# A partition shuffle on VectorE for the second rotation product, in batches 1 to 3 of softmax attention

## The chip, the cores and the metric

One core of one Trainium2 chip runs the whole kernel as one program. The metric is the device time of an execution in microseconds (us); lower is better. TensorE (PE) multiplies, VectorE (DVE) and ScalarE (ACT) work element by element and read its results from PSUM, GpSimd (POOL) works in SBUF alone, SyncE (SP) issues most transfers.

## The reference

Four batches of 1024 tokens with 128 channels go through six layers: mix, softmax attention, mix, expert layer, linear attention, expert layer. The change is in the rotation of softmax attention's queries and keys (16 heads of 8 channels):

```python
def apply_rotary(x, cos, sin):
    x1 = x[..., ::2]
    x2 = x[..., 1::2]
    x_rot = jnp.stack((-x2, x1), axis=-1).reshape(x.shape)
    return x * cos + x_rot * sin
...
qkv = x @ qkv_w.T + qkv_b
...
q = apply_rotary(q, cos, sin)
k = apply_rotary(k, cos, sin)
attn = jnp.einsum('bhqd,bhkd->bhqk', q, k) * scale
attn = jax.nn.softmax(attn, axis=-1)
out = jnp.einsum('bhqk,bhkd->bhqd', attn, v)
```

Each channel needs its neighbour's value: channel 2j that of 2j+1 and the other way round. The sign lies in the sine table.

## The kernel before

Softmax attention runs in 256 steps, 64 for each batch (`A_STEPS`: batch, half of the queries, group of four heads, tile of 128 keys). In step n TensorE makes the scores (L964) in three alternating pairs of PSUM banks, ScalarE takes two exponentials of 128x1024 (L1242), and TensorE multiplies the probabilities of step n-2 with the values (L979) into bank 6.

Everything else of the stage is side work, which `plan_attention` lays out ahead of time as a list of pieces for each step. `turn_of` takes a piece each from the first two of the waiting lists, and of these at most one that is a product. A product in two parts (`PRODUCT`, then `SAME_BANK`) fills two steps. On TensorE the side product of a step stands between its scores and its weighted sums; each other engine walks through the same lists in order. All side products of the stage use one PSUM bank, `AUX`, bank 7, so each waits until VectorE or ScalarE has emptied it after the one before.

The side work for a batch b from 1 to 3 (`attention_queries`, `attention_values`, `attention_maxima`) prepares it while an earlier one is attended to: normalise (`norm`), transpose (`xt`), four rotations (query halves 0 and 1, key halves 0 and 1), `split` and `norms` of each, `bound`, `max`, and the value products `val`. Channels lie on partitions in an order in which a channel and its neighbour are 8 apart (`PAIRS`). A rotation i is, before the change:

- two products `rot`, which 0 and 1 (L873), each in two parts of 256 columns: the weights, and the same weights with neighbours swapped;
- for each, on VectorE, bias added and multiplied with the cosine or sine table, from PSUM into `t_cos` or `t_sin` (L1074), which frees `AUX`. It first waits until GpSimd has added the rotation before (`a_roped`);
- on GpSimd `t_cos + t_sin` into `roped` (L1280).

`split` on VectorE squares `roped` (L1081), for keys sums it (L1083), and cuts it into three bf16 parts (L1097, L1098, L1100), which SP writes out and later loads as rows of `stack`. `norms` is a product on the squares (L883) with a maximum taken from PSUM by VectorE (L1104); it uses `AUX` too. `bound` is a chain of short VectorE operations with a product inside (L904), `max` ends with a transpose (L913), after which SP stores and loads the row shifts.

Between these pieces stand those of the second mix layer: `mt` (transpose, copied from `AUX` by VectorE at L789), `mx` (two multiplications on VectorE, L795 and L796), `mk`, `mr`, `mv` (products) and others, two groups of tokens at a time, and behind them the routing and scatters for the expert layer. `div`, `turn`, `proj` finish a half of a batch.

The work of batch b = 2 or 3 is started by the planner once that of b-1 is through and step 64(b-1) - `BATCH_AHEAD` is reached. `max` of a batch may not be listed before the scores of the batch two before it have been made (an assertion of the planner), as both use one `stack` buffer. The preparation of batch 0 lies ahead of the stage, in `plan_start`.

Of the kernel before, what the change touches and what calls it, by code (L numbers as in the profile page):

```python
# [17 lines left out]
ALU = mybir.AluOpType  # L18
# [4 lines left out]
BATCH, SEQ, DIM = 4, 1024, 128  # L23
# [3 lines left out]
BANK = 512  # L27
# [31 lines left out]
PAIRS = HEADS // 2  # L59
# [14 lines left out]
GROUP_PAIRS, PV_STEPS, STRIP = HEAD_GROUPS // SUBS, SUBS * TPB, SUBS * VW  # L74
A_STEPS = [(b, half, group, kt) for b in range(BATCH) for half in range(HALVES) for group in range(HEAD_GROUPS)
           for kt in range(TPB)]
STEPS_PER_BATCH, BATCH_AHEAD = len(A_STEPS) // BATCH, 32

L_LAG, L_START, NQ, NS, NST = HEAD_GROUPS, 1, 3, 8, 3
L_STEPS = [(g, c, gr) for g in range(GROUPS) for c in range(TPG) for gr in range(HEAD_GROUPS)]  # L80
# [25 lines left out]

def attention_queries(b):

    yield OTHER, ("norm", b, 0)
    for half in range(HALVES):
        yield PRODUCT, ("xt", b, half)

    def rotate(i):
        for which in range(2):
            yield PRODUCT, ("rot", b, i, which, 0)
            yield SAME_BANK, ("rot", b, i, which, 1)

    yield from rotate(0)  # L120
    for i in range(4):
        if i < 3:
            yield from rotate(i + 1)
        yield OTHER, ("split", b, i)
        yield PRODUCT, ("norms", b, i)
# [127 lines left out]
def plan_start(k):  # L253

    k.start = [("x_stats", 0), ("x_stats", 1), ("factors", 0, TPB), ("weights",), ("mn", 0), ("mn", 1), ("mt", 0), ("mt", 1),
               ("x_stats", 2), ("x_stats", 3), ("mk", 0), ("mr", 0), ("mk", 1), ("mr", 1), ("mv", 0), ("mv", 1), ("ms", 0), ("ms", 1),
               ("factors", 0, 2 * TPB)]
    side = [(kind, g) for kinds in (("mn",), ("mt",), ("mk", "mr"), ("mv",), ("ms",)) for g in (2, 3) for kind in kinds]
    later = [("x_stats", g) for g in range(4, GROUPS)]
    for _, piece in attention_queries(0):  # L260
        k.start.append(piece)
        if piece[0] == "norms" and later:
            k.start.append(later.pop(0))
        elif piece[0] == "split":
            k.start.append(side.pop(0))
    bound, shift = [piece for _, piece in attention_maxima(0)]
    k.start += [bound] + side[:2] + [piece for _, piece in attention_values(0)] + [shift] + side[2:]
    k.start += [("factors", TPB, TILES)]
    ring = 0
    for piece in k.start:  # L270
        if piece[0] in MIX_BANKS:
            k.banks.fill((piece[0], 0, piece[1]), MIX_BANKS.index(piece[0]) + 4 * (piece[1] == 1))
        elif key := bank_key(piece):
            k.banks.fill(key, 4 + ring % 4)
            ring += 1
    k.banks.end("start")


def plan_attention(k):

    k.true_after = {}
    works, k.a_plan, k.a_sums = [], [], []
    begin = {0: [list(attention_queries(1)) + list(attention_maxima(1))]}
    for b in range(2, BATCH):
        mixed = ("factors", b * TPB, (b + 1) * TPB)
# [5 lines left out]
    for n in range(len(A_STEPS) + A_LAG):  # L291
# [6 lines left out]
        if b < BATCH and n >= STEPS_PER_BATCH * (b - 1) - BATCH_AHEAD and {("max", b - 1), ("val", b - 1, 1, 1), ("factors", b * TPB, (b + 1) * TPB)} <= done:  # L298
            begin.setdefault(n + 1, []).append(list(attention_queries(b)) + list(attention_maxima(b)))
            next_batch += 1  # L300
# [44 lines left out]
def bank_key(piece):  # L345

    if piece[0] == "rot":
        return piece[:4] if piece[4] == 0 else None
    if piece[0] == "val":
        return piece[:3] if piece[3] == 0 else None  # L350
    if piece[0] in MIX_BANKS:
        return (piece[0], 1, piece[1])
    if piece[0] in ("xt", "norms", "bound", "max", "div", "turn", "proj"):
        return piece
    if piece[0] in ("lxt", "lz", "lv", "lkt", "lstate", "ldiv", "lturn", "lproj", "rext", "rscore", "rcount"):
        return piece
    return None
# [694 lines left out]
def dve_attention_side(V, k):  # L1052
    d, bias = k.attn, k.const["attn_b"]

    def side(piece):
        kind, b = piece[0], piece[1] if len(piece) > 1 else None
        bank, n = k.use.get(bank_key(piece), (None, None))
        if kind == "norm":
            dve_normalise(V, k, HALVES * b + piece[2], d.xn[:, :, :], k.a_xn)
        elif kind == "xt":  # L1060
            half = piece[2]
# [4 lines left out]
        elif kind == "rot" and piece[4]:  # L1066
            _, _, i, which, _ = piece
            qk, half = divmod(i, HALVES)
            bank, n = k.use[piece[:4]]
            V.wait_ge(k.full[bank], n + 1)  # L1070
            if 4 * b + i:
                V.wait_ge(k.a_roped, 4 * b + i)
            table, out = ((k.cos, d.t_cos), (k.sin, d.t_sin))[which]
            V.scalar_tensor_tensor(out[:, :], k.ps[:, bank, :], bias[:, 2 * qk + which:2 * qk + which + 1],  # L1074
                                   table[:, half * BANK:(half + 1) * BANK], ALU.add,
                                   ALU.mult).then_inc(k.free[bank], 1)
        elif kind == "split":
            i = piece[2]
            s = i % 2
# [21 lines left out]
        elif kind == "norms":  # L1101
            i = piece[2]
            V.wait_ge(k.full[bank], n + 1)
            V.tensor_reduce(d.longest[:, i:i + 1], k.ps[:, bank, :], AX_X, ALU.max).then_inc(k.free[bank], 1)  # L1104
        elif kind == "val" and piece[3]:
            half = piece[2]
            bank, n = k.use[piece[:3]]
# [14 lines left out]
        elif kind == "div":  # L1122
            _, _, groups, half = piece
            V.wait_ge(k.full[bank], n + 1)
            got = k.ps[:, bank, :].rearrange("p (t j c) -> p t j c", t=TPG, j=HPG)
            for sub in range(SUBS):
                instruction = V.reciprocal(d.inv[:, groups, sub, :, :], got[:, :, :, sub * VW + HD])
            dve_then(V, k, instruction)
            for sub in range(SUBS):
                group = SUBS * groups + sub  # L1130
                instruction = V.tensor_tensor(
                    d.heads_out[:, half, :, group * 32:(group + 1) * 32].rearrange("p t (j d) -> p t j d", d=HD),
                    got[:, :, :, sub * VW:sub * VW + HD], d.inv[:, groups, sub, :, :, None].broadcast_to([P, TPG, HPG, HD]), ALU.mult)
# [135 lines left out]
def pool_attention_side(G, k):  # L1269
    d = k.attn  # L1270

    def side(piece):
        kind, b = piece[0], piece[1] if len(piece) > 1 else None
        if kind == "rot" and piece[3] == piece[4] == 1:
            i = piece[2]
            bank, n = k.use[piece[:4]]
            G.wait_ge(k.free[bank], n + 1)
            if 4 * b + i >= 2:
                G.wait_ge(k.a_parts, 4 * b + i - 1)
            G.tensor_tensor(d.roped[:, i % 2, :], d.t_cos[:, :], d.t_sin[:, :], ALU.add).then_inc(k.a_roped, 1)  # L1280
        elif kind == "proj":
            g = HALVES * b + piece[2]
            bank, n = k.use[piece]
            G.wait_ge(k.free[bank], n + 1)
            xg = k.x[:, g * TPG:(g + 1) * TPG, :]
            bias = k.const["attn_rows"][:, 1, :][:, None, :].broadcast_to([P, TPG, DIM])
            G.tensor_tensor(xg, xg, bias, ALU.add).then_inc(k.a_added, 1)

    return side
# [1057 lines left out]
def macaron_kernel(nc, t):  # L2347
    k = Kernel()
    with ExitStack() as ctx:
# [3 lines left out]
        def signal(name):  # L2353
            return ctx.enter_context(nc.semaphore(name))

        def signals(name, count):
            return [signal(f"{name}{i}") for i in range(count)]
# [23 lines left out]
        with ExitStack() as late:  # L2381
# [21 lines left out]
            signal("mix_" + n) for n in ("xn", "act", "added", "zero", "weights", "relu", "diff", "inputs"))  # L2403
        k.a_zeroed, k.a_filled, k.a_xn, k.a_square, k.a_kof, k.a_shift, k.a_sums_out, k.a_exp, k.a_score, k.a_pv = (
            signal("a_" + n) for n in ("zeroed", "filled", "xn", "square", "kof", "shift", "sums_out", "exp", "score", "pv"))
        k.a_pv_zero, k.a_roped, k.a_parts, k.a_max_out, k.a_max_in, k.a_added, k.a_blank = (
            signal("a_" + n) for n in ("pv_zero", "roped", "parts", "max_out", "max_in", "added", "blank"))
        k.a_stack_in, k.a_parts_out = signals("a_stack_in", 2), signals("a_parts_out", 2)
        k.true_scored, k.true_reduced = signal("true_scored"), signal("true_reduced")
        k.true_laid = signal("true_laid")  # L2410
# [170 lines left out]
```

## Time and profile before

| | us |
|---|---|
| median of 3 runs | 1373.04 |
| lowest and highest | 1365.27, 1373.5 |
| profiled execution | 1369.4 |
| span of the profiled execution | 1367.4 |

The span goes from the first to the last instruction; 2.0 us of the execution lie around it. In the rows below, times are microseconds unless marked ns; PEld is the weight load of TensorE; L1242 is a line of the kernel; `out<-in` are the kernel's own names, where one buffer can serve several uses (`room`, `moe_xr`, `moe_gathered` hold attention's and the mix's intermediate tiles); a bracket at the end of a timeline row is the engine's idle time before it and what ended it. Rows of a timeline merge neighbours of the same kind (x2, x8).

### The profile page before, as it was taken

To read this page: it belongs to the slowest core of one execution; us is meant where nothing else is said; L and a number is where in the kernel's file an instruction comes from. 1 tells how busy PE (TensorE), PEld (TensorE's weight loads), DVE (VectorE), ACT (ScalarE), POOL (GpSimd) and SP (SyncE) were. 2 spreads that over 40 slices of the span, in tenths; PEclk is the share of its full clock that TensorE was granted. 3 is DMA by queue.
4 is the path that set the end of the run, shared out by engine and by line. 5 is a ranking of instruction groups with operands and counts; after the bars stand their busy time and mean duration, and the time that the engine had idled before them with its cause. 6 is when DMAs were issued, how large, how long until landed. Compare 5 with 4: busy or idle time off the path is not lost.

```text
span 1367.4 us, 20961 instructions
## 1 busy us (share of the span) xinstructions
PE 1096.7 (80%) x7616; PEld 512.7 (37%) x7616; DVE 654.1 (48%) x2066; ACT 809.2 (59%) x1164; POOL 373.9 (27%) x376
## 2 busy tenths in 40 slices
PE   3459899989989999999889399488778777898930
PEld 2332222222222321222256266244445444565620
DVE  5743545374454340433255055667666644633432
ACT  4328778787888899989744165444443322555510
POOL 2101111111101102332003623244431254253265
PEclk8569989999999999999999799789976868999975
DMA  4450440450038302000013223000000011233332
GB/s 137 64 87 12 70 71 12 59 80 2 1 53 154 95 3 95 34 16 26 13 39 89 85 77 83 18 21 20 19 17 1 12 33 40 58 112 88 114 91 68
DMA packets 83412, 74.07 MB, mean 54 GB/s; under 512 B 11249, under 2 KB 77681, under 8 KB 82417
## 3 DMA queue, kind: packets, MB, share of 16 engines
q1 hardware_dynamic: 73824, 55.06, 18.5%
q0 software_dynamic: 8192, 16.79, 4.0%
q8 instruction: 66, 1.08, 0.3%
q10 hardware_dynamic: 1296, 0.86, 0.2%
q14 instruction: 34, 0.27, 0.1%
HBM read 39.26 MB, written 33.42 MB: 53 GB/s over the span
## 4 chain that ended last, share of the span: by engine, by line
PE 54%; DVE 19%; ACT 11%; issue 4%; POOL 4%; DMA 2%; POOLq 0%; SPq 0%; DVEq 0%; ACTq 0%
PE ps L979 11%; PE ps L1651 9%; ACT attn_probs L1242 9%; PE ps L964 6%; PE ps L1677 4%; PE ps L582 3%; POOL moe_back L1596 3%; PE ps L873 2%; PE ps L1954 2%; PE ps L1663 2%; PE ps L1402 1%; DVE lin_scores L2083 1%; PE ps L1641 1%; POOL slots L1586 1%; DVE moe_xr L1097 1%
## 5 line engine op out<-in xcount | busy, mean ns | idle before, releaser
L1242 ACT ACTIVATE attn_probs<-ps 128x1024 f32<-128x1024 f32 x512 | 486.2, 1080 | 94.2 <-PE ps L964 94.1
L979 PE MATMUL ps<-attn_probs,attn_v 128*18 128x512 f32 x2048 | 276.5, 613 | 1.9 <-DVE room L1209 1.3
L964 PE MATMUL ps<-stack 50*128 50x512 bf16 x1024 | 168.0, 392 | 16.9 <-DMA stack<-row_maxima 10.8
L1586 POOL DMA_INDIRECT slots<-moe_xr,moe_slot x128 | 125.9, 984 | 193.5 <-ACT attn_probs L1242 78.7
L1596 POOL DMA_INDIRECT moe_back<-results,moe_slot x128 | 123.3, 963 | 134.6 <-PE ps L1641 101.9
L1651 PE MATMUL ps<-stack,lin_scores 128*128 x312 | 155.3, 621 | 0.0
L964 PEld LDWEIGHTS ps<-stack 50*128 50x128 bf16 x1024 | 34.3, 94 | 256.0 <-ACT attn_probs L1242 228.4
L1752 ACT ACTIVATE lin_scores<-ps 128x256 f32<-128x256 f32 x156 | 59.6, 384 | 117.3 <-PE ps L1651 117.2
L1725 DVE TENSOR_TENSOR lin_scores<-ps,lin_scores 128x256 f32<-128x256 f32 x156 | 59.1, 420 | 113.2 <-ACT lin_scores L1752 113.1
L1677 PE MATMUL ps<-stack,lin_scores 128*128 x624 | 84.4, 278 | 4.8 <-ACT lin_heads_out L1765 4.8
L1677 PEld LDWEIGHTS ps<-stack,lin_scores 128*128 128x128 f32 x624 | 76.8, 193 | 6.5 <-issue 6.5
L1280 POOL TENSOR_TENSOR room<-room 128x512 f32<-128x512 f32 x16 | 24.5, 1532 | 191.3 <-DVE room L1074 191.3
L1651 PEld LDWEIGHTS ps<-stack,lin_scores 128*128 128x128 f32 x312 | 56.0, 200 | 40.2 <-issue 40.2
L2083 DVE TENSOR_TENSOR lin_scores<-ps,c_causal 128x512 f32<-128x512 f32 x64 | 41.1, 684 | 53.7 <-PE ps L1954 53.7
L1718 DVE TENSOR_SCALAR lin_scores<-ps,c_norm_scale 128x256 f32<-128x256 f32 x80 | 37.9, 474 | 55.9 <-PE ps L1641 55.7
L979 PEld LDWEIGHTS ps<-attn_probs,attn_v 128*18 128x18 f32 x2048 | 34.9, 96 | 73.3 <-issue 50.0
L1074 DVE SCALAR_TENSOR_TENSOR room<-ps,c_attn_b,moe_xr 128x512 f32<-128x512 f32 x32 | 23.7, 748 | 79.9 <-PE ps L873 78.5
L1641 PE MATMUL ps<-c_ident,moe_gathered 128*128 128x128 f32 x156 | 33.0, 294 | 32.1 <-DMA moe_gathered<-slots 22.6
L2153 ACT ACTIVATE lin_scores<-ps 128x512 f32<-128x512 f32 x64 | 34.7, 594 | 40.4 <-PE ps L1954 40.4
L1663 PEld LDWEIGHTS ps<-c_ident,lin_scores 128*128 128x128 f32 x312 | 38.7, 142 | 37.5 <-issue 35.0
L1758 ACT ACTIVATE lin_scores<-ps 128x512 f32<-128x512 f32 x80 | 46.6, 583 | 6.7 <-PE ps L1663 3.8
L873 PE MATMUL ps<-room,c_qk_w 128*128 128x256 f32 x128 | 47.5, 478 | 1.9 <-DVE attn_longest L1104 1.9
(236 smaller groups left out, 1577.3 us busy)
## 6 DMA issues: line engine op xcount, KB each, us to landing
stack<-qk_parts SPq DMA_DIRECT2D x48, 256.0 KB, 9.1
moe_gathered<-slots SPq DMA_DIRECT2D x76, 128.0 KB, 2.3
results<-lin_heads_out SPq DMA_DIRECT2D x76, 128.0 KB, 1.8
slots<-zeros SPq DMA_DIRECT2D x2, 2496.0 KB, 14.8
qk_parts<-moe_xr SPq DMA_DIRECT2D x32, 128.0 KB, 5.0
qk_parts<-moe_xr SPq DMA_DIRECT2D x16, 192.0 KB, 2.8
stack<-in_expert_w SPq DMA_DIRECT2D x1, 3072.0 KB, 10.5
x<-in_x SPq DMA_DIRECT2D x8, 256.0 KB, 8.2
```

The source lines that it names most:

```text
L873: instruction = T.matmul(k.ps[:, bank, cols], w[:, 2 * qk + which, :], d.xt[:, half * BANK:(half + 1) * BANK][:, cols], start=True, stop=True)
L964: instruction = T.matmul(k.ps[:, SCORE_BANKS[i % 3][s], :], d.stack[b % 2][rows, 1, pair, kt * P:(kt + 1) * P], d.stack[b % 2][rows, 0, pa ...
L979: instruction = T.matmul(k.ps[32 * j:32 * j + STRIP, PV_BANK, :], d.v[:, b % 2, kt, first:first + STRIP], d.probs[:, n % A_PROBS, j * BANK ...
L1242: A.activation(d.probs[:, n % A_PROBS, 2 * e * BANK:2 * (e + 1) * BANK], k.ps[:, banks[0]:banks[1] + 1, :].rearrange("p a n -> p (a n)"), ...
L1586: G.indirect_dma_start(out=k.dram["slots"][half], out_offset=bass.IndirectOffsetOnAxis(ap=d.slot[:, s, at, c:c + 1], axis=0), in_=d.xr[:, ...
L1596: G.indirect_dma_start(out=k.back[:, at % RING, c, :], out_offset=None, in_=k.dram["results"][half], in_offset=bass.IndirectOffsetOnAxis(a ...
L1651: T.matmul(k.ps[:, bank, :], d.gt[:, u % NB, i, :], w[:, bass.ds(offset[u, i], 2 * HIDDEN)], start=True, stop=True).then_inc(k.full[bank], 1)
L1663: instruction = T.transpose(k.ps[:, bank, at:at + P], d.h[:, u % NB, i, c * P:(c + 1) * P], k.ident[:, :])
L1677: instruction = T.matmul(k.ps[:, bank, i * DIM:(i + 1) * DIM], d.ht[:, u % NB, i, c * P:(c + 1) * P], w[:, 2 * HIDDEN + c * DIM:][:, bass. ...
L1725: V.tensor_tensor(d.h[:, u % NB, i, :], k.ps[:, bank, 0:HIDDEN], d.silu[:, u % NB, i, :], ALU.mult).then_inc(k.free[bank], 1)
L1752: A.activation(d.silu[:, u % NB, i, :], k.ps[:, bank, HIDDEN:2 * HIDDEN], ACT_FN.Silu).then_inc(k.e_silu, 1)
L2083: V.tensor_tensor(d.scores[:, m % NS, :].rearrange("p (j t) -> p j t", j=HPG), k.ps[:, bank, :].rearrange("p (j t) -> p j t", j=HPG), caus ...
```

## The change

For batches 1 to 3 (`SWAPPED`) the second product of each rotation is left out. VectorE multiplies the cosine part from PSUM as before, then shuffles the same bank into `t_sin`: in each block of 32 partitions, row i takes row i XOR 8. The shuffle frees `AUX`. VectorE waits for its own shuffle and then adds the neighbour's bias and multiplies with the sine table in place, from SBUF. GpSimd's addition waits for a new semaphore, `a_sine`, set by that multiplication. Batch 0 stays as it was. `BATCH_AHEAD` falls from 32 to 18.

```diff
-STEPS_PER_BATCH, BATCH_AHEAD = len(A_STEPS) // BATCH, 32
+STEPS_PER_BATCH, BATCH_AHEAD = len(A_STEPS) // BATCH, 18
...
+SWAPPED = (2, 1, 1, 1)
+NEIGHBOUR = [i ^ PAIRS for i in range(32)]
...
     def rotate(i):
-        for which in range(2):
+        for which in range(SWAPPED[b]):
             yield PRODUCT, ("rot", b, i, which, 0)
             yield SAME_BANK, ("rot", b, i, which, 1)
...
-            V.scalar_tensor_tensor(out[:, :], k.ps[:, bank, :], bias[:, 2 * qk + which:2 * qk + which + 1],
-                                   table[:, half * BANK:(half + 1) * BANK], ALU.add,
-                                   ALU.mult).then_inc(k.free[bank], 1)
+            instruction = V.scalar_tensor_tensor(out[:, :], k.ps[:, bank, :], bias[:, 2 * qk + which:2 * qk + which + 1],
+                                                 table[:, half * BANK:(half + 1) * BANK], ALU.add, ALU.mult)
+            if SWAPPED[b] == 2:
+                instruction.then_inc(k.free[bank], 1)
+                return
+            V.stream_shuffle(d.t_sin[:, :], k.ps[:, bank, :], NEIGHBOUR).then_inc(k.free[bank], 1)
+            V.wait_ge(k.free[bank], n + 1)
+            V.scalar_tensor_tensor(d.t_sin[:, :], d.t_sin[:, :], bias[:, 2 * qk + 1:2 * qk + 2],
+                                   k.sin[:, half * BANK:(half + 1) * BANK], ALU.add, ALU.mult).then_inc(k.a_sine, 1)
...
-        if kind == "rot" and piece[3] == piece[4] == 1:
+        if kind == "rot" and piece[3] == SWAPPED[b] - 1 and piece[4]:
...
-            G.wait_ge(k.free[bank], n + 1)
+            if SWAPPED[b] == 2:
+                G.wait_ge(k.free[bank], n + 1)
+            else:
+                G.wait_ge(k.a_sine, 4 * sum(one == 1 for one in SWAPPED[:b]) + i + 1)
```

## Rows read from the trace of the kernel before

**Rows 1.** The page: span, busy time by engine, TensorE's granted clock in 40 slices.

```profile
span 1367.4 us, 20961 instructions
PE 1096.7 (80%) x7616; PEld 512.7 (37%) x7616; DVE 654.1 (48%) x2066; ACT 809.2 (59%) x1164; POOL 373.9 (27%) x376
PEclk8569989999999999999999799789976868999975
```

**Rows 2.** The page's groups: busy us, mean ns | idle before, releaser.

```profile
L1242 ACT ACTIVATE attn_probs<-ps 128x1024 f32<-128x1024 f32 x512 | 486.2, 1080 | 94.2 <-PE ps L964 94.1
L1074 DVE SCALAR_TENSOR_TENSOR room<-ps,c_attn_b,moe_xr 128x512 f32<-128x512 f32 x32 | 23.7, 748 | 79.9 <-PE ps L873 78.5
L1280 POOL TENSOR_TENSOR room<-room 128x512 f32<-128x512 f32 x16 | 24.5, 1532 | 191.3 <-DVE room L1074 191.3
```

**Rows 3.** The timeline, one rotation step of batch 3: start, length, what.

```profile
358.53 1.94 ACT L1242 ACTIVATE attn_probs<-ps 128x1024 f32<-128x1024 f32 x2 [0.21 <-PE ps L964]
...
358.63 0.70 PE L873 MATMUL ps<-room,c_qk_w 128*128 128x256 f32 x2
...
359.26 1.05 PE L979 MATMUL ps<-attn_probs,attn_v 128*18 128x512 f32 x8
...
360.68 1.94 ACT L1242 ACTIVATE attn_probs<-ps 128x1024 f32<-128x1024 f32 x2 [0.21 <-PE ps L964]
...
361.52 0.75 DVE L1074 SCALAR_TENSOR_TENSOR room<-ps,c_attn_b,moe_xr 128x512 f32<-128x512 f32 x1 [3.55 <-PE ps L873]
```

**Rows 4.** The chain that ended last, 510 to 545 us: start, length, what.

```profile
510.39 33.93 ACT attn_probs L1242 x37
```

**Rows 5.** The timeline, batch 1 around the first `split`.

```profile
128.08 0.75 DVE L1074 SCALAR_TENSOR_TENSOR room<-ps,c_attn_b,moe_xr 128x512 f32<-128x512 f32 x1 [3.55 <-PE ps L873]
...
128.91 1.66 POOL L1280 TENSOR_TENSOR room<-room 128x512 f32<-128x512 f32 x1 [7.18 <-DVE room L1074]
...
129.34 1.51 DVE L1097 CAST moe_xr<-room 128x512 bf16<-128x512 f32 x1
...
131.49 1.94 ACT L1242 ACTIVATE attn_probs<-ps 128x1024 f32<-128x1024 f32 x2 [0.17 <-PE ps L964]
131.61 0.43 DVE L1097 CAST moe_xr<-room 128x512 bf16<-128x512 f32 x1
...
133.14 0.69 DVE L789 COPY mix_xt<-ps 128x512 f32<-128x512 f32 x1
...
133.88 0.39 PE L883 MATMUL ps<-room,same_head_bf 128*128 128x512 bf16 x1 [2.21 <-DVE mix_xt L789]
...
134.20 1.54 PE L979 MATMUL ps<-attn_probs,attn_v 128*18 128x512 f32 x8
...
136.32 1.94 ACT L1242 ACTIVATE attn_probs<-ps 128x1024 f32<-128x1024 f32 x2 [2.89 <-PE ps L964]
```

**Rows 6.** Waits of TensorE, 95 to 440 us (total, times, longest), and one in the timeline.

```profile
PE ps L883 <- DVE mix_xt L789: 8.8, 4, 2.2
PE ps L904 <- DVE attn_by_head L1168: 6.7, 3, 3.4
...
410.09 0.41 PE L904 MATMUL ps<-attn_by_head,ones_f 128*128 128x32 f32 x2 [3.42 <-DVE attn_by_head L1168]
```

**Rows 7.** The timeline, batch 3: the rotation's product after the first `norms`.

```profile
375.93 0.70 PE L873 MATMUL ps<-room,c_qk_w 128*128 128x256 f32 x2 [0.96 <-DVE attn_longest L1104]
```

**Rows 8.** The timeline, batch 1: two multiplications on VectorE in a row.

```profile
140.82 0.74 DVE L795 SCALAR_TENSOR_TENSOR room<-room,c_mus,mix_xt 128x512 f32<-128x512 f32 x1
...
141.48 0.74 DVE L796 SCALAR_TENSOR_TENSOR mix_mixed_r<-room,c_mus,mix_xt 128x512 f32<-128x512 f32 x1
```

**Rows 9.** Busy time by stretch: PE, PEld, DVE, ACT, POOL, then granted clock, DMA.

```profile
112.00:129.00 17.00, 17.00 (x114) 4.29 (x112) 3.18 (x5) 15.33 (x16) 1.36 (x2) 1.00 0.00 1
129.00:140.00 11.00, 8.79 (x53) 2.17 (x49) 7.10 (x13) 6.68 (x8) 2.61 (x2) 0.84 0.15 36
...
370.00:410.00 40.00, 34.71 (x241) 7.83 (x240) 25.42 (x49) 35.27 (x38) 4.97 (x3) 1.00 0.26 45
405.00:416.00 11.00, 7.58 (x48) 1.89 (x51) 6.86 (x25) 6.64 (x8) 0.00 (x0) 0.84 1.00 120
```

More of the change, by code:

```diff
@@ L2405, in macaron_kernel @@
             signal("a_" + n) for n in ("zeroed", "filled", "xn", "square", "kof", "shift", "sums_out", "exp", "score", "pv"))
-        k.a_pv_zero, k.a_roped, k.a_parts, k.a_max_out, k.a_max_in, k.a_added, k.a_blank = (
-            signal("a_" + n) for n in ("pv_zero", "roped", "parts", "max_out", "max_in", "added", "blank"))
+        k.a_pv_zero, k.a_sine, k.a_roped, k.a_parts, k.a_max_out, k.a_max_in, k.a_added, k.a_blank = (
+            signal("a_" + n) for n in ("pv_zero", "sine", "roped", "parts", "max_out", "max_in", "added", "blank"))
         k.a_stack_in, k.a_parts_out = signals("a_stack_in", 2), signals("a_parts_out", 2)
```

## The prediction

> **What bounds the kernel now.** The page comes first: the span is 1367.4 us, TensorE is busy for 80% of it, ScalarE for 59%, VectorE for 48% [rows 1]. The groups of the page then say which stage the change is in: the exponentials of softmax attention (L1242) are 512 pieces, 486 us; the 32 multiplications of the rotation on VectorE (L1074) are 0.75 us each, the 16 additions on GpSimd (L1280) about 1.5 us [rows 2]. All of the change lies in the first half of that stage.
>
> The third view is the timeline of a step. One step of the planner is two exponentials on ScalarE; on TensorE it is the scores, at most one side product, then the weighted sums. With a rotation piece in it, the exponentials of one step start at 358.53 and of the next at 360.68: 2.15 us. ScalarE works for 1.94 of it by the merged row (two pieces overlap at their ends) and then waits 0.21 for the scores, which stand on TensorE behind 0.70 us of rotation product and 1.05 of weighted sums [rows 3]. So TensorE sets such a step. The chain of waits shows the other kind: from 510.4 us it stays on ScalarE for 37 exponentials in 33.93 us, 0.917 each, so 1.83 a step [rows 4]. Without a side product, ScalarE sets the step.
>
> The fourth thing to see is who makes TensorE stand still. After the last piece of a rotation (batch 1, step 14) VectorE has one multiplication left (128.08), then the seven operations of `split`, then the copy of a mix transpose (133.14). The `norms` product of step 16 needs the one side bank AUX, which that copy frees: TensorE idles 2.21 us until 133.88, and the exponentials of steps 16 and 17 start 4.83 us apart (131.49, 136.32) [rows 5]. The list of waits has four such waits, 8.8 us in all, and three of `bound` on VectorE, 6.7 us, one of them 3.42 us (batch 3, 410.09) [rows 6]. In batch 3, where no mix stands between, a rotation's product waits 0.96 us for the reduction of the `norms` before it [rows 7]. So VectorE, at 48%, is the bound wherever a `split` is near.
>
> **The change part by part.** *Products removed.* Each rotation has two `rot` products of two pieces; twelve rotations (batches 1 to 3) lose one each, 24 pieces. The planner gives a step one product at most, so 24 steps fall from 2.15 to 1.83 us [rows 3, 4]: 24 x 0.32 = 7.7 us gained. It can't be more: in a step without product, ScalarE is the floor.
>
> *Work added on VectorE.* The sine multiplication stays one instruction per rotation but reads a shuffled copy; new is the shuffle, 128x512 f32 from PSUM. No row shows a shuffle. Below, the quickest row of 512 columns is a cast, 0.43 us; above, the slowest is GpSimd's addition, 1.66 us; the nearest is the copy of the same shape from PSUM on the same engine, 0.69 us [rows 5]. I take 0.69. The Trainium skill (VectorE: DVE Perf Modes, section Rules for kernel authors) gives about 2400 ns for a shuffle of 2048 columns whatever the permutation; scaled straight to 512 columns that is an estimate of 0.60 us, and the sum would be 0.8 us lower.
>
> What counts is where this work stands. Before, one multiplication followed a rotation's last product; now cosine, shuffle and sine follow it. In a row VectorE starts these 0.66 apart (140.82 to 141.48) [rows 8], so 0.66 + 0.69 = 1.35 us more stand ahead of everything queued behind on VectorE: `split`, the mix's copies, the reductions that free AUX. The new wait of VectorE on its own semaphore adds under 0.1. GpSimd's addition waits for the sine instead of the bank; nothing behind it on GpSimd is due sooner.
>
> *The order.* Followed, the planner's rules give for batches 1 and 2: rotations 0 and 1, `split` 0 with a mix transpose, `norms` 0, rotation 2, `split` 1 with a mix transpose, `norms` 1, rotation 3, `split` 2 (next to `div` or a mix product), `norms` 2, `split` 3, `norms` 3. Between two `norms` lie two pieces instead of four, so VectorE has 4.3 us less to catch up. TensorE waits behind the longer queue at `norms` 0, at `norms` 1 and once in the run of `split` 2 to `norms` 3: three places in each of two batches. In batch 3 it is rotation 2, rotation 3 and the end (`norms` 3 and the `div` that now follows it): three more. Nine places x 1.35 = 12.2 us. At `norms` 1 of batches 1 and 2 the mix's two multiplications (0.66 and 0.67 apart) now come just ahead as well [rows 8]; but the cast that today waits for GpSimd's addition (1.51 us against 0.43) then comes after it [rows 5]: 1.33 - 1.08 = 0.25, twice, 0.5 us. Together 12.7 us lost.
>
> *The later start.* `BATCH_AHEAD` 18 lets batch 2 begin at step 47 (44 now) and batch 3 at 111 (97 now). `bound` and `max` of batch 3 move from steps 129 and 130 to about 138 and 139, behind the value products, when VectorE has no `split` left. The three `bound` waits are 6.7 us with 3.42 in batch 3 [rows 6]; the other two average 1.6, so this one gives back about 1.8 us. What else moves: SP's writes of the parts and its loads of the stack, all due by step 192 for batch 3, some 50 steps off; the zeroing of the slots behind them on SP; and the mix and routing pieces with GpSimd's 32 scatters, two steps later, with the last at step 238 of 258. The stage's remaining exponentials hide all of it; if they did not, it would be two steps, 3.7 us.
>
> *The clock.* After the 2.21 us wait the weighted sums take 1.54 us and not 1.05 [rows 3, 5], and the granted clock over 129 to 140 us is 0.84 against 1.00 before it and 1.00 over 370 to 410 us, where the waits are 0.96; after the 3.42 us wait it is 0.84 again [rows 9]. 11 us x 0.16 = 1.76 us of TensorE's time per spell at 1.2 GHz. Waits of 0.96 + 1.35 = 2.3 us in batch 3 reach the length that brought a spell: two new ones, and the one at `bound` goes: +1.8 us net.
>
> *Sum.* -7.7 + 12.7 - 1.8 + 1.8 = +5.0 us. The profiled execution took 1369.4 us (span 1367.4 and 2.0 around it), so 1374.4, **1374 us**. The median of the runs shown is 1373.04, 3.6 above that execution; the forecast is in the terms of the latter.
>
> **The rivals.** *VectorE's queue hides it (A).* In the even stretches VectorE idles 3.55 us before a multiplication [rows 3], TensorE runs ahead in steps that ScalarE sets, and there are more of these now. If no place shows, only the gain stays: -7.7 - 1.8 = -9.5, 1360 us. Against it: TensorE already waits on VectorE in every `norms` with a mix beside it [rows 6].
>
> *The clock takes more (B), slower.* If each of the nine longer waits brings a spell of its own or lengthens one, eight more x 1.76 = 14 us: 1388 us. It decides from five more spells on (1374.4 + 8.8 = 1383.2, 1% above 1369.4). For it: both waits read with clocks above two microseconds had one [rows 9]. Against it: six of the nine waits exist already and have paid. By the Trainium skill (TensorE: Matmul & The Clock Gate, Part 1: The HAM clock gate) throttled is the default state and activity releases it, so longer idling speaks for this rival; the trace agrees in direction with 0.84 after the wait.
>
> *The shuffle is dear (C), slower.* At 1.66 us, the upper bound, each of the nine places costs 0.97 more: +8.7, 1383 us, just at 1%.
>
> That the products don't go away can be left out: the piece list is shortened by name, and partitions 8 apart lie in one block of 32.
>
> **How the numbers follow.** Forecast 0.63, its own range 1368 to 1381 (nine places may be seven or twelve, 1.35 each, and one spell either way); A 0.18; B 0.10; C 0.09. One per cent, 13.7 us, is about what a measurement of this kernel tells from no change. Faster by that needs A with two spells fewer: 0.03. Slower: B and a third of C, 0.13. Within: 0.84. The range 1361 to 1387 takes the forecast, the upper half of A, most of B and C.
>
> **What would show it.** Steps that lost a piece at 1.83 us; a shuffle row near 0.69 us; `norms` waits of 3.5 us where 2.2 stand now; rotation waits of 2.3 us in batch 3; `bound` of batch 3 under 2 us; more slices of PEclk under 9 between 95 and 440 us. Waits unchanged would mean A; a lower mean clock with the same waits, B; a shuffle over 1 us, C. I am wrong most easily in the count of places.

## The result and the profile after

The changed kernel takes 1385.56 us (median of 10 runs, 1383.18 to 1389.95) where the kernel before takes 1369.06 (10 runs, 1365.27 to 1375.38): ratio 1.0119, 95% interval 1.0098 to 1.0140. That is 16.5 us slower, over 1%. The forecast was 1374, 5.0 us slower and within 1%; its own range ended at 1381, the wide one at 1387.

The page of the profile after; these rows answer to [rows 1, 2]. The span is 17.9 us longer than before's 1367.4.

```profile
span 1385.3 us, 20864 instructions
PE 1090.5 (79%) x7568; PEld 505.9 (37%) x7568; DVE 664.7 (48%) x2090; ACT 806.3 (58%) x1164; POOL 372.6 (27%) x376
PEclk8669899899999999999999889788977679899975
L1252 ACT ACTIVATE attn_probs<-ps 128x1024 f32<-128x1024 f32 x512 | 483.6, 1095 | 116.0 <-PE ps L968 115.8
L1293 POOL TENSOR_TENSOR room<-room 128x512 f32<-128x512 f32 x16 | 24.6, 1539 | 187.2 <-DVE room L1085 159.9
```

TensorE has 6.2 us less work, ScalarE's exponentials take what they took, VectorE has 10.6 us more. Yet ScalarE waits 116.0 us for the scores where it waited 94.2: the time is lost in softmax attention, in TensorE's waits.

The stretch with the preparation of batches 1 to 3, by stretch as in [rows 9], from 95 us up to the exponentials beside the same mix product of batch 3; first the kernel before, then the changed one.

```profile
95.00:440.35 345.35, 317.38 (x2112) 90.61 (x2108) 166.78 (x436) 277.48 (x292) 44.51 (x35) 0.94 0.30 48
```

```profile
95.00:463.46 368.46, 315.39 (x2090) 86.33 (x2089) 176.38 (x460) 278.37 (x296) 44.60 (x35) 0.92 0.29 48
```

It is 23.1 us longer. The product stands two steps later in the changed plan, 3.7 us by [rows 4], so some 19.4 us are lost here, 0.6 of them because the stage's first scores start 0.6 us later: all of the span's difference. VectorE works 9.6 us more, of which the twelve shuffles are 8.7. The granted clock is 0.92 in place of 0.94.

What the shuffle costs, from the instructions of its line in the changed kernel (min, median, max in ns, first and last start):

```profile
L1083 DVE LOAD_MASK_SELECT room<-ps x12: 13/14/15, 116.4 to 417.0; - x12
L1083 DVE STREAM_SHUFFLE room<-ps x12: 720/725/731, 116.4 to 417.0; 128x512 f32<-128x512 f32 x12
```

Who makes TensorE wait, 95 to 455 us (total us, times, longest), the list that answers to [rows 6]. The row left out behind the first is a transfer that the stage's first scores wait for, 11.1 us; the kernel before has it too, 10.8 us, just ahead of its window.

```profile
PE ps L887 <- DVE mix_xt L793: 16.7, 4, 4.8
...
PE ps L983 <- DVE room L1219: 8.1, 4, 3.5
PE ps L887 <- DVE moe_gathered L804: 5.0, 2, 3.1
PE ps L586 <- DVE moe_gathered L575: 4.9, 2, 2.5
PE ps L877 <- DVE attn_longest L1114: 4.8, 2, 2.4
PE ps L908 <- DVE attn_by_head L1178: 2.4, 3, 1.1
PE ps L887 <- DVE room L1091: 2.0, 2, 1.5
```

The same list before, from which [rows 6] has the first two rows, goes on so:

```profile
PE ps L756 <- DVE mix_xt L789: 3.1, 1, 3.1
PE ps L883 <- DVE moe_gathered L800: 2.9, 2, 1.7
...
PE ps L873 <- DVE attn_longest L1104: 1.9, 2, 1.0
```

All waits for VectorE in these lists, the short ones too, add up to 26.3 us before and 48.6 after. The four `norms` behind a mix transpose went from 8.8 to 16.7. New is L983 for L1219: the weighted sums themselves, which fill bank 6, wait until VectorE has copied the last finished sums out of it, as it does once in 16 steps. New is also L586 for L575, 4.9 us (0.3 before): mix transposes wait for VectorE's normalisation.

The longest `norms` wait, in the timeline of the changed kernel (batch 1, rotation 2, then `split` 1 and `norms` 1), to be held against [rows 5]:

```profile
133.61 0.75 DVE L1078 SCALAR_TENSOR_TENSOR room<-ps,c_attn_b,moe_xr 128x512 f32<-128x512 f32 x1 [4.12 <-PE ps L877]
...
134.29 0.73 DVE L1083 STREAM_SHUFFLE room<-ps 128x512 f32<-128x512 f32 x1
...
135.05 0.75 DVE L1085 SCALAR_TENSOR_TENSOR room<-room,c_attn_b,moe_xr 128x512 f32<-128x512 f32 x1
...
135.72 0.75 DVE L799 SCALAR_TENSOR_TENSOR room<-room,c_mus,mix_xt 128x512 f32<-128x512 f32 x1
135.88 1.71 POOL L1293 TENSOR_TENSOR room<-room 128x512 f32<-128x512 f32 x1 [7.48 <-DVE room L1085]
136.38 1.76 DVE L800 SCALAR_TENSOR_TENSOR mix_mixed_r<-room,c_mus,mix_xt 128x512 f32<-128x512 f32 x1
...
137.13 1.94 ACT L1252 ACTIVATE attn_probs<-ps 128x1024 f32<-128x1024 f32 x2 [0.27 <-PE ps L968]
...
138.66 0.41 DVE L1107 CAST moe_xr<-room 128x512 bf16<-128x512 f32 x1
...
141.37 0.69 DVE L793 COPY mix_xt<-ps 128x512 f32<-128x512 f32 x1
...
142.11 0.61 PE L887 MATMUL ps<-room,same_head_bf 128*128 128x512 bf16 x1 [4.81 <-DVE mix_xt L793]
...
142.65 1.91 PE L983 MATMUL ps<-attn_probs,attn_v 128*18 128x512 f32 x8
...
145.14 1.94 ACT L1252 ACTIVATE attn_probs<-ps 128x1024 f32<-128x1024 f32 x2 [6.07 <-PE ps L968]
```

VectorE idles 4.12 us before the cosine multiplication, and then works without a pause from 133.61 to the end of the copy at 142.06: cosine, shuffle, sine, the mix's two multiplications, six operations of `split`, copy. That is 8.45 us in one piece, for `norms` two steps after the rotation's product. TensorE waits 4.81 for it, the weighted sums behind run at 1.91 for 1.05, and two exponentials start 8.01 us apart (137.13, 145.14) where the longest such step of [rows 5] took 4.83.

The new kind of wait, timeline of the changed kernel; the last two rows are the end of batch 3's preparation:

```profile
191.43 1.05 PE L983 MATMUL ps<-attn_probs,attn_v 128*18 128x512 f32 x8 [1.99 <-DVE room L1219]
...
317.66 1.05 PE L983 MATMUL ps<-attn_probs,attn_v 128*18 128x512 f32 x8 [2.33 <-DVE room L1219]
...
427.29 0.68 DVE L1219 COPY room<-ps 128x512 f32<-128x512 f32 x1
...
428.12 1.92 PE L983 MATMUL ps<-attn_probs,attn_v 128*18 128x512 f32 x8 [3.53 <-DVE room L1219]
```

VectorE's loop makes this copy behind all pieces of its step; here it stands behind `split` 2 and `split` 3 (418.39 to 427.29 without a pause), and bank 6 is free only at 427.97. The waits at 191.43 and 317.66 have no `split` ahead of them: the copy stands behind the mix layer's normalisation factors at the first, and behind its normalisation and two multiplications at the second. The two waits of the mix transposes (2.5 and 2.4 us, at 304.32 and 454.22) stand behind such factors too, the second with `max` between.

Where the preparation is over little has changed; the chain that ended last, 528 to 563 us, has the 0.917 us for an exponential of [rows 4]:

```profile
533.65 30.26 ACT attn_probs L1252 x33
```

### The profile page after: what moved, and what is told of

It reads as the page before. It is cut to its first block, busy times and chain, and to the rows that moved or that the text cites. A ratio compares the mean times of both kernels' runs of the same rounds, so it can differ in the third digit from the quotient of the medians.

```text
span 1385.3 us, 20864 instructions
## 1 busy us (share of the span) xinstructions
PE 1090.5 (79%) x7568; PEld 505.9 (37%) x7568; DVE 664.7 (48%) x2090; ACT 806.3 (58%) x1164; POOL 372.6 (27%) x376
## 4 chain that ended last, share of the span: by engine, by line
PE 51%; DVE 20%; ACT 13%; POOL 4%; issue 4%; DMA 2%; POOLq 0%; SPq 0%; DVEq 0%; ACTq 0%
ACT attn_probs L1252 11%; PE ps L983 9%; PE ps L1664 9%; PE ps L968 5%; PE ps L1690 4%; PE ps L586 4%; POOL moe_back L1609 3%; PE ps L1967 2%; PE ps L1676 2%; PE ps L1654 1%; DVE lin_scores L2096 1%; PE ps L877 1%; DVE room L1108 1%; PE ps L1891 1%; PE ps L1927 1%
## 5 line engine op out<-in xcount | busy, mean ns | idle before, releaser
L1252 ACT ACTIVATE attn_probs<-ps 128x1024 f32<-128x1024 f32 x512 | 483.6, 1095 | 116.0 <-PE ps L968 115.8
L983 PE MATMUL ps<-attn_probs,attn_v 128*18 128x512 f32 x2048 | 279.2, 618 | 10.4 <-DVE room L1219 9.8
L968 PE MATMUL ps<-stack 50*128 50x512 bf16 x1024 | 172.6, 395 | 19.5 <-DMA stack<-row_maxima 11.1
L983 PEld LDWEIGHTS ps<-attn_probs,attn_v 128*18 128x18 f32 x2048 | 35.1, 97 | 81.2 <-issue 52.6
L1654 PE MATMUL ps<-c_ident,moe_gathered 128*128 128x128 f32 x156 | 32.7, 292 | 32.5 <-DMA moe_gathered<-slots 23.4
L543 DVE BATCH_NORM_STATS2 stats<-x 128x6 f32<-128x128 f32 x192 | 41.6, 279 | 20.0 <-POOL x L851 6.9
L586 PE MATMUL ps<-c_ident,room 128*128 128x128 f32 x132 | 26.5, 335 | 29.2 <-DVE room L575 10.8
## 6 DMA issues: line engine op xcount, KB each, us to landing
stack<-in_expert_w SPq DMA_DIRECT2D x1, 3072.0 KB, 10.6
```

What stands on the lines that cost most here:

```text
L586: instruction = T.transpose(k.ps[:, bank, i * P:(i + 1) * P], source(i), k.ident[:, :])
L968: instruction = T.matmul(k.ps[:, SCORE_BANKS[i % 3][s], :], d.stack[b % 2][rows, 1, pair, kt * P:(kt + 1) * P], d.stack[b % 2][rows, 0, pa ...
L983: instruction = T.matmul(k.ps[32 * j:32 * j + STRIP, PV_BANK, :], d.v[:, b % 2, kt, first:first + STRIP], d.probs[:, n % A_PROBS, j * BANK ...
L1252: A.activation(d.probs[:, n % A_PROBS, 2 * e * BANK:2 * (e + 1) * BANK], k.ps[:, banks[0]:banks[1] + 1, :].rearrange("p a n -> p (a n)"), ...
```

## The experiments

After the result two theories stood against each other. **S (spacing):** the second product filled two steps, and these were the time in which VectorE caught up; without them the pieces that need VectorE come closer together. **L (later start):** `BATCH_AHEAD` 18 moves the preparation of batches 2 and 3 to worse places. Beside them stood the shuffle's own time. The first four runs share 13 runs of the kernel before (1370.67 us), the next four 14 others (1370.81), the last two 7 others (1370.9).

**Empty steps behind the rotation's product.** Two pieces without work stand where the second product stood, and `BATCH_AHEAD` is 32 again, so each other piece stands in its step of before.

```diff
-STEPS_PER_BATCH, BATCH_AHEAD = len(A_STEPS) // BATCH, 18
+STEPS_PER_BATCH, BATCH_AHEAD = len(A_STEPS) // BATCH, 32
...
             yield SAME_BANK, ("rot", b, i, which, 1)
+        for part in range(2 if SWAPPED[b] == 1 else 0):
+            yield (PRODUCT, SAME_BANK)[part], ("gap", b, i, part)
```

> The changed kernel with the old spacing: where the second product stood, the planner lists two pieces that do nothing, right behind each rotation's product, and BATCH_AHEAD is 32 again, so every other piece is in the step it had before the change. Theory S (spacing): the loss comes from pieces that now follow each other two steps sooner than VectorE can work them off; here 24 steps lose their product (24 x 0.32 = 7.7 us) and VectorE has two free steps behind each rotation, so 1355 to 1363 us. Theory V (VectorE's added work itself): the shuffle and the sine multiplication stand ahead of the split here too, so 1369 us or more. Theory L (later start by BATCH_AHEAD): as S, about 1361 us.

Measured 1349.17 us, ratio 0.9849 (0.9832 to 0.9865): 21.5 faster than before, 36.4 faster than the change, and some 6 under the range of S. The timeline of this run, batch 1 around the first `split`, the place of [rows 5]:

```profile
118.95 14.87 ACT L1254 ACTIVATE attn_probs<-ps 128x1024 f32<-128x1024 f32 x16 [0.21 <-PE ps L970]
...
125.07 0.75 DVE L1080 SCALAR_TENSOR_TENSOR room<-ps,c_attn_b,moe_xr 128x512 f32<-128x512 f32 x1 [5.24 <-PE ps L879]
...
131.58 0.69 DVE L795 COPY mix_xt<-ps 128x512 f32<-128x512 f32 x1
...
132.64 1.05 PE L985 MATMUL ps<-attn_probs,attn_v 128*18 128x512 f32 x8 [0.85 <-DVE mix_xt L795]
...
134.06 1.94 ACT L1254 ACTIVATE attn_probs<-ps 128x1024 f32<-128x1024 f32 x2 [0.24 <-PE ps L970]
```

Sixteen exponentials run without a pause, and TensorE's wait at `norms` is 0.85 us, not 2.21 (the record of the `norms` product is missing here, so the wait shows at the weighted sums behind it, with the product's own time in it). All waits for VectorE in 95 to 440 us add up to 18.9 us. The clock of the stretch, by stretch:

```profile
97.00:420.00 323.00, 298.65 (x2078) 83.59 (x2083) 175.44 (x461) 277.10 (x296) 45.81 (x37) 0.96 0.33 52
```

VectorE is as busy as in the changed kernel (175.4 and 176.4 us), ScalarE too, and the stretch holds about the same work. Work alone doesn't make the loss; where it stands does.

**The same empty steps ahead of the product.** Work and number of steps are those of the last run, but VectorE gets the product two steps later.

```diff
     def rotate(i):
+        for part in range(2 if SWAPPED[b] == 1 else 0):
+            yield (PRODUCT, SAME_BANK)[part], ("gap", b, i, part)
         for which in range(SWAPPED[b]):
```

> As e1, with the two empty pieces ahead of each rotation's product and not behind it, so that cosine, shuffle and sine multiplication all stand between the rotation's last product and what follows, at the old spacing. Theory S with the prediction's term of 1.35 us a place: 1369 - 7.7 + about eight places x 1.35 = 1368 to 1374 us, and TensorE's waits at norms about 1.4 us longer than before. Theory V: 1375 us or more. Theory L: 1361 us.

Measured 1371.41 us, ratio 1.0007 (0.9991 to 1.0022), 22.2 more than with the empty steps behind. The timeline at the same place:

```profile
127.26 0.75 DVE L1080 SCALAR_TENSOR_TENSOR room<-ps,c_attn_b,moe_xr 128x512 f32<-128x512 f32 x1 [5.24 <-PE ps L879]
...
133.76 0.69 DVE L795 COPY mix_xt<-ps 128x512 f32<-128x512 f32 x1
...
135.04 1.91 PE L985 MATMUL ps<-attn_probs,attn_v 128*18 128x512 f32 x8 [4.08 <-DVE mix_xt L795]
...
137.53 1.94 ACT L1254 ACTIVATE attn_probs<-ps 128x1024 f32<-128x1024 f32 x2 [4.81 <-PE ps L970]
```

The cosine multiplication starts 2.19 us later than in the last run (127.26, 125.07), the copy 2.18 later, and TensorE waits 4.08 us in place of 0.85. The edit moves no other piece. This shows the mechanism of S: two steps between product and `norms` are worth 22.2 us more than the same two ahead of the product. Ahead of it they aren't worth nothing: this run is some 14 us faster than the change, with `BATCH_AHEAD` changed as well, and as fast as the kernel before. It lies in the range worked out with the prediction's two prices, 0.32 us for a product and 1.35 for a place, so at the old spacing these hold, as far as one time can tell.

**The kernel before with the later start.** `BATCH_AHEAD` 18 alone:

```diff
-STEPS_PER_BATCH, BATCH_AHEAD = len(A_STEPS) // BATCH, 32
+STEPS_PER_BATCH, BATCH_AHEAD = len(A_STEPS) // BATCH, 18
```

> The kernel before with BATCH_AHEAD 18 alone (both products, no shuffle). Theory L: 1377 us or more. Theories S and V: 1366 to 1373 us, since spacing and VectorE's work are as before and the later batches have steps to spare.

Measured 1381.58 us, ratio 1.0081 (1.0064 to 1.0098): 10.9 slower. So L holds in the plan of before. There `max` of batch 3 comes in step 148, among the mix and routing pieces, where in the changed kernel, with shorter rotations, it comes in step 139. Its list of waits, 95 to 460 us, has both kinds that were new in the changed kernel, though no rotation is shorter:

```profile
PE ps L979 <- DVE room L1209: 6.1, 3, 2.9
...
PE ps L582 <- DVE moe_gathered L571: 2.5, 1, 2.5
```

**The change without shuffle.** The sine multiplication reads the unshuffled bank, so that each channel is combined with itself; the shuffle and the wait on it are left out, and GpSimd's addition waits for the bank again (this part of the edit isn't shown).

```diff
-            V.stream_shuffle(d.t_sin[:, :], k.ps[:, bank, :], NEIGHBOUR).then_inc(k.free[bank], 1)
-            V.wait_ge(k.free[bank], n + 1)
-            V.scalar_tensor_tensor(d.t_sin[:, :], d.t_sin[:, :], bias[:, 2 * qk + 1:2 * qk + 2],
-                                   k.sin[:, half * BANK:(half + 1) * BANK], ALU.add, ALU.mult).then_inc(k.a_sine, 1)
+            V.scalar_tensor_tensor(d.t_sin[:, :], k.ps[:, bank, :], bias[:, 2 * qk + 1:2 * qk + 2],
+                                   k.sin[:, half * BANK:(half + 1) * BANK], ALU.add, ALU.mult).then_inc(k.free[bank], 1)
```

> The changed kernel without the shuffle and the wait behind it: the sine multiplication reads the unshuffled bank, so each channel is combined with itself and not with its neighbour; the plan and the products are those of the change. Theory S: VectorE's chain is 0.8 us shorter at nine places, so 1377 to 1380 us, still above before. Theory V: the loss goes with the shuffle, 1360 to 1368 us. Theory L: 1377 us.

Measured 1376.71 us, ratio 1.0052 (1.0036 to 1.0069). The twelve shuffles, 8.7 us of work, are worth 8.9 us of the change's 16.5. Without them, with the products gone and nothing new on VectorE, the kernel is still slower than before. Its list of waits, 95 to 455 us (the `norms` products have no records here either, so their waits stand at L983):

```profile
PE ps L983 <- DVE mix_xt L793: 14.8, 4, 4.3
...
PE ps L983 <- DVE room L1217: 9.6, 4, 3.5
```

The two largest waits for VectorE of the changed kernel are there without any shuffle.

**The second product put back, unread.** As the first run, with the second product made in the two steps; VectorE still shuffles. Only TensorE's part of the edit is shown.

```diff
+        elif kind == "gap":
+            qk, half = divmod(piece[2], HALVES)
+            bank, n = k.use[piece]
+            T.wait_ge(k.free[bank], n)
+            T.matmul(k.ps[:, bank, PIECES[piece[3]]], w[:, 2 * qk + 1, :],
+                     d.xt[:, half * BANK:(half + 1) * BANK][:, PIECES[piece[3]]], start=True, stop=True)
```

> e1 with the second product made after all in the two empty steps, into the side bank once it is free; nothing reads it. So TensorE's work and the plan are those of the kernel before, and VectorE has the shuffle's work more, started two steps earlier. If the saved products are worth 24 x 0.32 = 7.7 us as the prediction's first term has it, 1357 us; the rest of e1's gain, some 13 us, would then come from VectorE's earlier start alone. If the products are worth most of e1's gain: 1365 us or more.

Measured 1355.88 us, ratio 0.9888 (0.9848 to 0.9928). The 24 products are worth 6.7 us (1355.88 - 1349.17), near the 7.7 of the prediction. With all products of before and the shuffles on top, this kernel is still 14.9 us faster than before: VectorE has its last input two steps earlier.

**The change with a less late start.** `BATCH_AHEAD` 20 in the changed kernel, the most that the planner's assertion allows there; `max` of batch 2 and 3 come in steps 65 and 129 (75 and 139 with 18).

```diff
-STEPS_PER_BATCH, BATCH_AHEAD = len(A_STEPS) // BATCH, 18
+STEPS_PER_BATCH, BATCH_AHEAD = len(A_STEPS) // BATCH, 20
```

> The changed kernel with BATCH_AHEAD 20 in place of 18, the most that its planner takes: batch 2 starts at step 45, its maxima are at 65 (75 with 18), those of batch 3 at 129 (139). Theory L (later start costs): 1373 to 1378 us, some 10 us under the change. Theory S (spacing): 1383 to 1388 us, as the pieces stand as close as before.

Measured 1386.17 us, ratio 1.0129 (1.0088 to 1.0170): as slow as with 18. As far as the changed plan lets it be tried, an earlier start gains nothing, and L falls for the change itself. Some waits change places: bank 6 and the mix transposes' normalisation have 6.7 us where the change has 13.0, but `bound` has 5.5 where it has 2.4, and a mix product waits 3.1 for the copy of a mix transpose where none did.

**The empty steps with the late start.** The first run with `BATCH_AHEAD` 18, so the changed kernel and nothing but the two empty pieces; `max` of batch 3 in step 148.

```diff
             yield SAME_BANK, ("rot", b, i, which, 1)
+        for part in range(2 if SWAPPED[b] == 1 else 0):
+            yield (PRODUCT, SAME_BANK)[part], ("gap", b, i, part)
```

> e1 with BATCH_AHEAD 18: the maxima of batches 2 and 3 come at steps 84 and 148 (79 and 130). Theory L: 1349 + 11, as in the kernel before, 1360 us, with long steps behind step 130 where late pieces meet the routing. Theory S: 1347 to 1353 us.

Measured 1358.05 us, ratio 0.9916 (0.9883 to 0.9948). Against the changed kernel the empty pieces alone are worth 27.5 us. Against the first run the late start costs 8.9, as it cost 10.9 in the kernel before: the range of S, 1347 to 1353, was too low, and L's 1360 nearer. Its list of waits has one place of it, `bound` (5.8 us in the first run):

```profile
PE ps L910 <- DVE attn_by_head L1180: 11.1, 3, 4.7
```

**One empty step.** As the first run, one piece in place of two, with `BATCH_AHEAD` 24.

```diff
+        for part in range(1 if SWAPPED[b] == 1 else 0):
+            yield (PRODUCT, SAME_BANK)[part], ("gap", b, i, part)
```

> e1 with one empty step behind each rotation in place of two, and BATCH_AHEAD 24 (maxima of batch 3 at step 130 as before). One step without a product is 1.8 us and VectorE's two further operations are 1.4, so by theory S most of the room is there: 1350 to 1362 us; if the room must be two steps, 1365 us or more.

Measured 1373.96 us, ratio 1.0015 (0.9995 to 1.0035): 11.6 faster than the change, but S had expected more. The time doesn't follow the number of steps in a straight line: the first step gives 11.6 us, the second 24.8 (with `BATCH_AHEAD` changed as well).

**Empty steps and no shuffle.** The first run with the edit of the fourth; each channel is combined with itself again.

```diff
+        for part in range(2 if SWAPPED[b] == 1 else 0):
+            yield (PRODUCT, SAME_BANK)[part], ("gap", b, i, part)
...
-            V.stream_shuffle(d.t_sin[:, :], k.ps[:, bank, :], NEIGHBOUR).then_inc(k.free[bank], 1)
```

> e1 without the shuffle and the wait behind it (each channel is combined with itself, not with its neighbour). Without the empty steps the shuffle was worth 1385.6 - 1376.7 = 8.9 us. Theory S: with two free steps behind each rotation its 0.73 us has room, so 1345 to 1350 us, as e1. If the shuffle costs its time wherever it stands: 12 x 0.73 = 8.8 us less than e1, 1340 us.

Measured 1340.63 us, ratio 0.9784 (0.9732 to 0.9836), 8.5 less than with the shuffle. S had expected that two free steps hide the shuffle; they don't. Its list has 15.5 us of waits for VectorE in the pieces that make up 18.9 in the first run; where the rest of the 8.5 comes from isn't settled, and the intervals of this run and the first, taken on two chips, just touch.

**Empty steps that other products may use.** The pieces are marked so that the planner may give the step a product of another list; `BATCH_AHEAD` 28.

```diff
+        for part in range(2 if SWAPPED[b] == 1 else 0):
+            yield OTHER, ("gap", b, i, part)
```

> e1 with the two empty pieces marked as using no product, so the planner may put a product of another list into these steps, and BATCH_AHEAD 28 (maxima of batches 2 and 3 at steps 65 and 129). Theory S: the room behind a rotation partly fills with the mix's pieces, whose copies stand in VectorE's queue too, so no better than e1: 1349 to 1365 us. If only the distance to the next norms counts: 1345 to 1350 us.

Measured 1341.33 us, ratio 0.9790 (0.9738 to 0.9841): 29.6 faster than before, under both expected ranges, and the fastest version that computes everything. By its interval it may be little better than the first run. In its list of waits no `norms` waits for a mix transpose any more, and the granted clock, by stretch, is 0.98, against 0.92 in the changed kernel and 0.96 in the first run:

```profile
95.00:420.00 325.00, 302.67 (x2125) 84.98 (x2122) 180.38 (x464) 281.85 (x302) 46.87 (x37) 0.98 0.33 54
```

## Why the prediction missed the size

**Right.** The products go: their steps fall to the floor of ScalarE, and the gain of 7.7 us measured 6.7. The shuffle, taken at 0.69 us, took 0.725. The 0.60 us estimated from the Trainium skill (VectorE: DVE Perf Modes, Rules for kernel authors) was further off. The order of the pieces came as worked out. Batch 3's two waits of a rotation's product, forecast at 2.3 us each, are 2.4 each. The cast of `split` 1 no longer waits for GpSimd (0.41 us). `bound` gives back, though more than 1.8: its three waits fell from 6.7 to 2.4.

**The step that failed: "Nine places x 1.35 = 12.2 us".** The waits of the two lists, set against the prediction's working:

| TensorE waits for VectorE, us | before | forecast | after |
|---|---|---|---|
| `norms` for the mix's copy, four | 8.8 | 14.7 | 16.7 |
| rotation for `norms`, batch 3, two | 1.9 | 4.6 | 4.8 |
| `bound`, three | 6.7 | 4.9 | 2.4 |
| all others | 8.6 | 12.7 | 11.7 |
| weighted sums for the copy out of bank 6 | 0 | 0 | 8.1 |
| mix transposes for the normalisation | 0.3 | 0.3 | 4.9 |
| sum | 26.3 | 37.2 | 48.6 |

The forecast column is that of before with the prediction's 12.7 and -1.8: four places x 1.35 and 0.5 in the first line, two places in the second, three in the fourth. These four lines together are 35.6 us, 1.3 under their forecast of 36.9. Inside them one term was mis-sized: the 0.25 us at `norms` 1 of batches 1 and 2 is 1.27, as the stall behind GpSimd was not saved but passed on (last section). Twice 1.02 are the 2.0 us by which the first line exceeds its forecast. What was missed are the last two: 13.0 us of waits of kinds that before has at 0.3. The prediction counted only places where a product waits for `AUX`. But VectorE's queue also empties bank 6, which the weighted sums need free once in 16 steps, and it makes the mix's input. With two steps fewer for each rotation every later piece moved against these. Of the 13.0 us, 3.8 stand behind a `split` (the copy at 427.29 and one of 0.28 us); the other 9.2 stand behind pieces of the mix and `max`, with no rotation or `split` just ahead. The later start alone gives the kernel before 8.6 us of the same two kinds, and with `BATCH_AHEAD` 20 the changed kernel has 6.7 and is no faster. So they seem to come from how the moved pieces happened to fall, which counting places by rotation couldn't see. The prediction named the count of places as its weakest point; it was a whole kind that lacked.

**The clock was the second miss.** Forecast was +1.8 us. The time lost to the clock over the stretch is 345.35 x 0.06 = 20.7 us before and 368.46 x 0.08 = 29.5 after: +8.8, five spells of 1.76 and not one. These sums take in time in which TensorE waits as well, so they overlap with the waits. Both waits shown above have it: granted clock and busy time over these two stretches of the changed kernel,

```profile
133.00:147.00 14.00, 9.13 (x53) 1.91 (x53) 8.96 (x14) 7.44 (x8) 1.71 (x1) 0.88 0.23 50
421.00:434.00 13.00, 7.98 (x47) 2.15 (x45) 8.19 (x18) 6.53 (x8) 0.00 (x0) 0.74 0.93 145
```

read 0.88 and 0.74: 14 x 0.12 = 1.7 us are one spell, 13 x 0.26 = 3.4 us are two. In [rows 9] either wait had one (11 x 0.16 = 1.76). So rival B had its size nearly right (1388) and half of the cause: the clock took 7.0 us more than forecast, but the waits themselves 11.4 more.

**The sum again.** -7.7 + 22.3 (the waits) + 8.8 (the clock) = +23.4, and the span grew by 17.9. About 5.5 us of it were not on the path; a lower clock during a wait, or a wait in a step that ScalarE would have set, are the likely places, which no run here separates.

**The rivals.** The measured time lies above the forecast's own range, and inside the wide one only because that took in most of B and C; that it does is luck of the sum and no success of its mechanism. A, that VectorE's longer queue is hidden, is refuted by the list of waits; yet the runs with empty steps show a plan in which most of it is hidden, and give 1349 and 1341 us. C, a dear shuffle, falls with 0.725 us, though its reasoning that shuffle time comes out nearly one for one is borne out: 8.9 us for 8.7 of work. L, the later start, costs 9 to 11 us in the two plans where it moves `max` of batch 3 to step 148 (which of the moved pieces costs it isn't separated), and two steps of it nothing in the changed plan. What the edit did beyond its instructions is the spacing: 27.5 us, shown by one edit on the changed kernel.

## What to carry to other kernels

A side product that is taken out of a hand-planned schedule takes its steps with it, and these may have been the time in which another engine caught up: try the change with the empty steps left in place, behind the product, before judging the instruction that replaces it. Count the waits by everything that the longer queue releases (here bank 6 and the mix's input, not the shared bank alone), and again for every piece that the plan moves, and look at how long the engine works in one piece (8.45 us here), not at its average of 48%.

## What was not expected of the hardware

The mix's second multiplication took 1.76 us at 136.38, beside GpSimd's addition of 135.88 to 137.59, and 0.74 in [rows 8]. Of seven such multiplications two took over 1 us, this one and the one at the same place of batch 2:

```profile
248.33 1.71 POOL L1293 TENSOR_TENSOR room<-room 128x512 f32<-128x512 f32 x1 [8.49 <-DVE room L1085]
248.83 1.76 DVE L800 SCALAR_TENSOR_TENSOR mix_mixed_r<-room,c_mus,mix_xt 128x512 f32<-128x512 f32 x1
```

So at `norms` 1 of batches 1 and 2 the cast's stall (1.51 us in [rows 5], of which the prediction had counted 1.08 us as saved) passed to the instruction that stood there in its place. The Trainium skill (SBUF — State Buffer, section Who interferes with whom) says that a VectorE instruction with two inputs in SBUF contends with a GpSimd instruction that reads SBUF, over the pair of ports that they share, and that the later one is held up for the whole instruction. The trace agrees: either multiplication, begun 0.5 us after its addition, takes 1.02 us longer than alone and ends behind it.

The shuffle of 128x512 f32 from PSUM costs as much as a copy of that shape (0.725 and 0.69 us), and loading its mask 14 ns.
